# A second set of PSUM banks for every other unit in the last third of a fused RNN and mixture-of-experts kernel

## The chip, the cores and the metric

One Trainium2 chip, one core. The metric is the device time of one execution in microseconds (us), the median of the runs; lower is better. The engines are named as in the profile: PE (TensorE matmuls; PEld its weight loads), DVE (VectorE), ACT (ScalarE), POOL (GpSimd), SP (SyncE).

## The reference

Input `x` is 32 sequences x 256 steps x 128 features, all in fp32.

```
# block 1: gated recurrence, state of 16
xn  = layernorm(x) * ln_w + ln_b
u   = xn @ Ws.T + bs + xn @ Wi.T + bi
h_t = tanh(h_(t-1) @ A.T + u_t)                 # 256 steps, one after the other
x   = layernorm(x + (h @ Wo.T + bo) * sigmoid(xn @ Wg.T + bg) + x)

# block 2: 8 experts of width 176, best 2 of each token, and a shared expert
scores = softmax(x @ gate_w.T); idx = top2(scores + gate_b); w = scores[idx]
expert(v) = silu((v @ w1 + b1) * (v @ w3 + b3)) @ w2 + b2
y   = sum over the 2 chosen experts of w * expert_e(x)  +  shared_expert(x)
out = layernorm(x + y)
```

## The kernel before, in words

**Tiles and slots.** The 256 steps are cut into 16 tiles of 16 steps, 512 tokens each. Everything is laid out at build time on a line of slots n. Each engine walks the slots in order and issues what belongs to a slot, with semaphore waits in front; the slots fix only the order within each engine, not the time. Slots 0 to 255 hold one recurrence step each.

**Pages and units.** After block 1, each token's row is scattered by GpSimd (`scatter_in`, L578) into per-expert regions of a DRAM buffer `xs`. A page is 256 rows of one expert. There are 71 pages; pages 0 to 32 belong to a first table, 33 to 70 to a second. The shared expert's work is 32 half tiles of 256 tokens. Each page or half tile is a unit; there are 103 of them. From slot 250 on, one unit starts in each slot: three pages, then a shared half tile, and so on, up to unit 76; units 77 to 99 are pages alone; 100 to 102 are shared.

**One unit on the engines.** With DENSE pacing the order in each engine's queue is:

- SP loads the page's rows `xp` and its expert's weights `wp`.
- PE transposes the page (L1429, bank `pt`; shared half tiles need none), then writes `w3` into bank `p3` (`up_w3`, L1275), `w1` into `p1` (`up_w1`, L1280), and the last 48 columns of both into `ph` (`up_rest`, L1285).
- ACT copies the transpose (L698, xpT), then `t3a = p3 + bias` (L638), `t3b` from `ph` (L643), and, when both products are there, `hid = silu(z)` (L650).
- DVE multiplies: `za` from `p1` and `t3a` (L1078), `zb` from `ph` and `t3b` (L1083).
- PE's `down` (L1292, L1293) writes `hid @ w2` into bank `py`. It stands in PE's queue behind the next unit's three matmuls.
- DVE's `result` takes `py` out: to `yp` for a page (L1104), to `yb` for a shared half tile (L1099). It bumps `evacuated`. For a page it first waits until page j-5 has been scattered (5 `yp` buffers, `y_scattered`).
- POOL scatters `yp` in two indirect DMAs to DRAM `ys` (`scatter_out`, L585). In slots 274 to 290 these alternate in POOL's queue with the last tiles' `scatter_in`.

In slot n the queues read: PE: down(n-3), transpose, then w3, w1, rest of unit n-1. ACT: transpose copy, t3a, t3b, silu. DVE: result, za, zb. The text calls a unit by its number and not by its slot; unit 50 starts in slot 287.

**Waits of the banks.** w3 of u waits for `t3a_ready` of u-1, w1 for `za_ready` of u-1, rest for `zb_ready` of u-1, and down of u for `evacuated` of u-1 (and its own `hid_ready`).

**Sums.** From slot 319 the results are added up by tile: load from `ys`, add, layernorm, store. Tiles 0 to 5 are added on DVE alone, between the units. From tile 6 on, PE adds three quarters of a tile in PSUM (`last_sum`, L1333 to L1335), in turn in the banks `po = [pu0, pu1, pm, pt]`, behind the down of unit 101 and later. The recurrence's banks `pu0`, `pu1` and the gate's and logits' bank `pm` have no user between the end of the recurrence's work and these sums.

Of the kernel before, what the change touches and what calls it, by code (L numbers as in the profile page):

```python
# [6 lines left out]
def rnn_gate_moe_block(nc, x, Ws, bs, Wi, bi, Wo, bo, Wg, bg, ln_w, ln_b, A,  # L7
                       gate_w, gate_b, w1, b1, w3, b3, w2, b2, sw1, sb1, sw3, sb3, sw2, sb2, out):
    fp32, bf16, int32 = mybir.dt.float32, mybir.dt.bfloat16, mybir.dt.int32
    ALU, ACT, AX = mybir.AluOpType, mybir.ActivationFunctionType, mybir.AxisListType  # L10

    B, S, D = x.shape
    N = A.shape[0]
    E, _, H = w1.shape
    P = 128
# [3 lines left out]
    TILES = S // STEPS  # L19
# [9 lines left out]
    PAGE, HALF = 2 * P, 2  # L29
    PAGES = [-((E * (PAGE - 1) - 2 * TOK * EARLY) // PAGE)]  # L30
# [10 lines left out]
    W1A, W3A, WB, W2A, W2B, WIDE = 0, P, 2 * P, 3 * P, 4 * P, 5 * P  # L41
    BIAS = WB + REST
# [19 lines left out]
    GROUPS = [(0, 1), (2, 3), (4, 5), (6, 7), (8, 9), (10, 11), (12, 13), (14, 15)]  # L62
# [7 lines left out]
    RATE = {9: 0.5, 11: 2, 13: 2, 15: 2}  # L70

    PAD_AT, PAGES_FROM = 277, 250
    LOOK = 4
    NX, NW, NH, NY, NT, NE, NL, NG, NS, NP, NB = 10, 7, 3, 5, 5, 8, 5, 3, 3, 3, 4

# [53 lines left out]
    UNITS = lay_out_units()  # L129
    UNIT_AT = {unit[0]: u for u, unit in enumerate(UNITS)}  # L130
    SHARED_UNIT = {unit[2:4]: u for u, unit in enumerate(UNITS) if unit[1] == "shared"}
    UNIT_OF_PAGE = {unit[2]: u for u, unit in enumerate(UNITS) if unit[1] == "page"}
# [55 lines left out]
    def stage(what, n):  # L188
        return [u for u, slot in enumerate(SLOT) if slot[what] == n]
# [3 lines left out]

    def pages_at(what, n):
        return [(u, UNITS[u][2]) for u in stage(what, n) if UNITS[u][1] == "page"]

    def page_start(j):
        return UNITS[UNIT_OF_PAGE[j]][0]
# [3 lines left out]
    for j in range(sum(PAGES)):  # L202
        n = page_start(j) - LOOK
        if j >= NW:
# [39 lines left out]
    with ExitStack() as ctx:  # L244
# [86 lines left out]
        t3a, t3b = [sb(f"t3a{i}", [P, PAGE]) for i in range(2)], [sb(f"t3b{i}", [REST, PAGE]) for i in range(2)]  # L331
        z, hid = [sb(f"z{i}", [P, 2 * PAGE]) for i in range(2)], [sb(f"hid{i}", [P, 2 * PAGE]) for i in range(NH)]
# [11 lines left out]
        pu = [pb(f"pu{i}") for i in range(2)]  # L344
        pm = pb("pm")
        pt, p1, p3, ph, py = pb("pt"), pb("p1"), pb("p3"), pb("ph"), pb("py")
        po = [pu[0], pu[1], pm, pt]

        def transposer(k):
            return pt if k < LATE else pu[k % 2]  # L350
# [20 lines left out]
        v_ready, second_copied = sem("v_ready"), [sem(f"second_copied{i}") for i in range(NE)]  # L371
        half_kept = [sem(f"half_kept{i}") for i in range(NE)]
        x1T_ps, x1T_ready = sem("x1T_ps"), sem("x1T_ready")
        lg_ps, lg_ready, route_step, th_ready = sem("lg_ps"), sem("lg_ready"), sem("route_step"), sem("th_ready")
        held_ready, rank_ps, place_ready, gain_ready = sem("held_ready"), sem("rank_ps"), sem("place_ready"), sem("gain_ready")
        count_ps, table_step, table_ready = sem("count_ps"), sem("table_step"), sem("table_ready")
# [4 lines left out]
        xpT_ps, xpT_ready, w3_ps = sem("xpT_ps"), sem("xpT_ready"), sem("w3_ps")  # L381
        t3a_ready, t3b_ready = sem("t3a_ready"), sem("t3b_ready")
        za_ready, zb_ready, hid_ready, down_ps = sem("za_ready"), sem("zb_ready"), sem("hid_ready"), sem("down_ps")
        w1_ps, wb_ps = sem("w1_ps"), sem("wb_ps")
        evacuated, y_scattered = sem("evacuated"), [sem(f"y_scattered{i}") for i in range(NY)]
# [7 lines left out]
        def wait(eng, s, v):  # L393
            if v > 0:
                eng.wait_ge(s, v)
# [30 lines left out]
        TABLE, ROOT, THIRD = 23, 8, 0.375 ** 0.5  # L426
# [187 lines left out]
        def _(act):  # L614
# [15 lines left out]
            def bias_of(u, col, height, base=0):  # L630
                if UNITS[u][1] == "shared":
                    return weights[base:base + height, E, BIAS + col:BIAS + col + 1]
                return wp[UNITS[u][2] % NW][base:base + height, BIAS + col:BIAS + col + 1]

            def third_a(u):
                wait(act, za_ready, u - 1)
                act.wait_ge(w3_ps, u + 1)
                nc.scalar.activation(t3a[u % 2][:, :], p3[:, 0:PAGE], ACT.Identity, bias=bias_of(u, 1, P)).then_inc(t3a_ready, 1)  # L638

            def third_b(u):  # L640
                wait(act, zb_ready, u - 1)
# [73 lines left out]
        def _(v):  # L715
# [355 lines left out]
            def packed_of(u):  # L1071
                return weights[:, E, :] if UNITS[u][1] == "shared" else wp[UNITS[u][2] % NW][:, :]

            def gate_a(u):
                wait(v, hid_ready, u - 1)
                v.wait_ge(t3a_ready, u + 1)
                v.wait_ge(w1_ps, u + 1)
                nc.vector.scalar_tensor_tensor(out=z[u % 2][:, 0:PAGE], in0=p1[:, 0:PAGE], scalar=packed_of(u)[:, BIAS:BIAS + 1],  # L1078
                                               in1=t3a[u % 2][:, :], op0=ALU.add, op1=ALU.mult).then_inc(za_ready, 1)

            def gate_b(u):
# [4 lines left out]

            def result(u):
                v.wait_ge(down_ps, u + 1)
                y = py[:, 0:PAGE].rearrange("p (h d) -> p h d", h=HALF)
                if UNITS[u][1] == "shared":  # L1090
                    k, half = UNITS[u][2:4]
                    v.wait_ge(normed["mid"], k + 1)
                    qs = slice(half * HALF, (half + 1) * HALF)
                    if half == 1 and k >= APART:
                        v.wait_ge(half_kept[k % NE], 16 * kept_of(k))
                        own = yb[k][:, qs, :]
                    else:
                        own = x1_rows(k, 0)[:, qs, :]
                    tt(out=yb[k][:, qs, :], in0=y, in1=own, op=ALU.add).then_inc(evacuated, 1)  # L1099
                else:  # L1100
                    j = UNITS[u][2]
                    if j >= NY:
                        v.wait_ge(y_scattered[j % NY], page_done(j - NY))
                    tt(out=yp[j % NY][:, :, :], in0=y, in1=xp[j % NX][:, :, GAIN].unsqueeze(2).to_broadcast([P, HALF, D]),  # L1104
                       op=ALU.mult).then_inc(evacuated, 1)
# [109 lines left out]
        def _(pe):  # L1215
# [42 lines left out]
            def unit_of(u):  # L1258
# [2 lines left out]
                    return weights[:, E, :], x1T_half(a, g)  # L1261
                return wp[a % NW][:, :], xpT[a % NP][:, :]

            def up_w3(u):
                kind, a = UNITS[u][1:3]
                w, src = unit_of(u)
                if u == 0:
                    pe.wait_ge(biases_ready, 1)
                if kind == "shared":
                    pe.wait_ge(x1T_ready, a + 1)  # L1270
                else:
                    pe.wait_ge(wp_loaded[a % NW], 16 * (a // NW + 1))
                    pe.wait_ge(xpT_ready, a + 1)
                wait(pe, t3a_ready, u)
                nc.tensor.matmul(p3[:, 0:PAGE], w[:, W3A:W3A + P], src, start=True, stop=True).then_inc(w3_ps, 1)  # L1275

            def up_w1(u):
                w, src = unit_of(u)
                wait(pe, za_ready, u)
                nc.tensor.matmul(p1[:, 0:PAGE], w[:, W1A:W1A + P], src, start=True, stop=True).then_inc(w1_ps, 1)  # L1280

            def up_rest(u):
                w, src = unit_of(u)
# [2 lines left out]

            def down(u, h):
                w = unit_of(u)[0]
                wait(pe, evacuated, u)
                pe.wait_ge(hid_ready, u + 1)  # L1290
                o = py[:, h * D:(h + 1) * D]
                nc.tensor.matmul(o, hid[u % NH][:, h * P:(h + 1) * P], w[:, W2A:W2A + D], start=True, stop=False)  # L1292
                ins = nc.tensor.matmul(o, hid[u % NH][:, PAGE + h * P:PAGE + (h + 1) * P], w[:, W2B:W2B + D], start=False, stop=True)  # L1293
                if h == HALF - 1:
                    ins.then_inc(down_ps, 1)
# [25 lines left out]
            def last_sum(k):  # L1321
                i = k
                if i == SOON:
                    pe.wait_ge(v_ready, TILES)
                    pe.wait_ge(lg_ready, TILES)
                    pe.wait_ge(xpT_ready, sum(PAGES))
                    pe.wait_ge(table_ready, 2)
                    pe.wait_ge(x1T_ready, TILES)
                pe.wait_ge(yl_loaded[i % NL], 16 * (i // NL + 1))
                pe.wait_ge(evacuated, max(SHARED_UNIT[k, h] for h in range(HALF)) + 1)  # L1330
                wait(pe, normed["out"], i - 3)
                bank = po[i % 4][:, 0:FOLD * D].rearrange("p (q d) -> p q d", q=FOLD)
                nc.tensor.matmul(bank, ident[:, :], yl[i % NL][:, 0:FOLD, 0, :], start=True, stop=False)  # L1333
                nc.tensor.matmul(bank, ident[:, :], yl[i % NL][:, 0:FOLD, 1, :], start=False, stop=False)
                nc.tensor.matmul(bank, ident[:, :], yb[k][:, 0:FOLD, :], start=False, stop=True).then_inc(po_ps, 1)  # L1335

            first_down = SLOT[0]["down"]
            for n in range(BEGIN, END):
# [62 lines left out]
                if k is not None:  # L1401
# [3 lines left out]
                    for q in range(Q):  # L1405
                        ins = nc.tensor.matmul(pm[:, q * E:(q + 1) * E], x1T_half(k, q // HALF)[:, q % HALF * P:(q % HALF + 1) * P], gwT[:, :],  # L1406
                                               start=True, stop=True, skip_group_check=True)
# [55 lines left out]
```

## Time and profile before

| what | value |
|---|---|
| median of 3 runs | 517.06 us (516.9 to 523.76) |
| profiled execution | 517.55 us |
| its span, first to last instruction | 515.8 us |
| mean granted TensorE clock | 0.955 |
| busy: PE / PEld / DVE / ACT / POOL | 451.1 / 353.6 / 347.0 / 336.7 / 302.0 us |

The profiled execution's time is its span and 1.75 us around it. A busy share says how long an engine had an instruction in flight; matmuls are pipelined and their ends modelled, so a PE that is busy all the time can still be waiting a little between them.

### The profile page before, as it was taken

To read this page: it belongs to the slowest core of one execution; us is meant where nothing else is said; L and a number is where in the kernel's file an instruction comes from. 1 tells how busy PE (TensorE), PEld (TensorE's weight loads), DVE (VectorE), ACT (ScalarE), POOL (GpSimd) and SP (SyncE) were. 2 spreads that over 40 slices of the span, in tenths; PEclk is the share of its full clock that TensorE was granted. 3 is DMA by queue.
4 is the path that set the end of the run, shared out by engine and by line. 5 is a ranking of instruction groups with operands and counts; after the bars stand their busy time and mean duration, and the time that the engine had idled before them with its cause. 6 is when DMAs were issued, how large, how long until landed. Compare 5 with 4: busy or idle time off the path is not lost.

```text
span 515.8 us, 11180 instructions
## 1 busy us (share of the span) xinstructions
PE 451.1 (87%) x2842; PEld 353.6 (69%) x2842; DVE 347.0 (67%) x1562; ACT 336.7 (65%) x870; POOL 302.0 (59%) x331
## 2 busy tenths in 40 slices
PE   5879999999999988877898996899999998988691
PEld 3546766666666665666897875788888887777350
DVE  5454589898888989665757782345544568778772
ACT  3645777777777775464575764557677777777454
POOL 4100003777776775575677777777666577777232
PEclk9978999999999999799998998889999999999886
DMA  3663112333333222596465675567666588882472
GB/s 111 132 230 113 54 37 84 97 95 99 93 93 95 77 80 74 151 259 193 135 177 145 182 204 165 159 197 215 208 182 197 176 268 251 285 283 84 163 245 102
DMA packets 58228, 79.81 MB, mean 155 GB/s; under 512 B 11182, under 2 KB 37803, under 8 KB 58166
## 3 DMA queue, kind: packets, MB, share of 16 engines
q1 hardware_dynamic: 49516, 62.17, 41.7%
q0 software_dynamic: 8640, 16.93, 9.5%
q8 instruction: 24, 0.39, 0.3%
q14 instruction: 38, 0.31, 0.2%
q10 hardware_dynamic: 10, 0.00, 0.0%
HBM read 47.85 MB, written 25.84 MB: 143 GB/s over the span
## 4 chain that ended last, share of the span: by engine, by line
PE 48%; DVE 20%; issue 10%; POOL 9%; ACT 8%; SPq 2%; DMA 2%; ACTq 0%; DVEq 0%; POOLq 0%
PE py L1292 7%; PE p L1275 6%; PE py L1293 5%; PE pu L1347 5%; PE p L1280 5%; PE ph L1285 5%; POOL ys L585 4%; POOL xs L578 4%; PE pt L1429 2%; DVE z L1083 2%; PE pm L1406 2%; ACT hT L659 2%; DVE z L1078 2%; PE pu L1234 2%; ACT t3b L643 1%
## 5 line engine op out<-in xcount | busy, mean ns | idle before, releaser
L585 POOL DMA_INDIRECT ys<-yp,xp x142 | 145.0, 1021 | 58.6 <-issue 36.0
L578 POOL DMA_INDIRECT xs<-x,place_i x128 | 124.7, 974 | 58.9 <-issue 22.7
L659 ACT ACTIVATE hT<-pu,bu 16x32 f32<-16x32 f32 x256 | 78.7, 308 | 61.3 <-PE pu L1347 56.2
L650 ACT ACTIVATE hid<-z 128x512 f32<-128x512 f32 x103 | 64.7, 628 | 65.8 <-DVE z L1083 65.2
L1347 PEld LDWEIGHTS pu<-hT,aT 128*66 128x66 f32 x512 | 54.4, 141 | 58.0 <-ACT hT L659 52.9
L1347 PE MATMUL pu<-hT,aT 128*66 128x32 f32 x512 | 78.6, 241 | 11.9 <-ACT hT L659 11.7
L1078 DVE SCALAR_TENSOR_TENSOR z<-p,wp,t3a 128x256 f32<-128x256 f32 x71 | 34.3, 483 | 61.1 <-ACT t3a L638 54.5
L1292 PE MATMUL py<-wp,hid 128*128 128x128 f32 x284 | 59.2, 290 | 12.4 <-DVE yp L1104 9.7
L1292 PEld LDWEIGHTS py<-wp,hid 128*128 128x128 f32 x284 | 45.0, 192 | 27.9 <-DVE yp L1104 19.5
L1293 PE MATMUL py<-wp,hid 128*128 128x128 f32 x284 | 55.4, 277 | 0.0
L566 POOL TENSOR_TENSOR rstd_in<-ve_in,neghalf 128x4 f32<-128x4 f32 x16 | 16.4, 1027 | 66.3 <-DVE ve_in L793 66.2
L1275 PE MATMUL p<-xpT,wp 128*128 128x256 f32 x142 | 44.0, 393 | 0.0
L1293 PEld LDWEIGHTS py<-wp,hid 128*128 128x128 f32 x284 | 43.6, 194 | 0.0
L1280 PE MATMUL p<-xpT,wp 128*128 128x256 f32 x142 | 43.5, 389 | 0.0
L1285 PE MATMUL ph<-xpT,wp 128*128 128x256 f32 x142 | 43.3, 387 | 0.1
L643 ACT ACTIVATE t3b<-ph,wp 48x256 f32<-48x256 f32 x71 | 33.5, 471 | 8.8 <-PE ph L1285 7.3
L1104 DVE TENSOR_TENSOR yp<-py,xp 128x256 f32<-128x256 f32 x71 | 29.3, 413 | 13.9 <-DMA ys<-yp,xp 12.9
L1083 DVE SCALAR_TENSOR_TENSOR z<-ph,wp,t3b 48x256 f32<-48x256 f32 x71 | 33.7, 475 | 5.1 <-ACT t3b L643 4.8
L638 ACT ACTIVATE t3a<-p,wp 128x256 f32<-128x256 f32 x71 | 33.4, 470 | 3.5 <-PE p L1275 3.0
L1292 PE MATMUL py<-weights,hid 128*128 128x128 f32 x128 | 29.0, 311 | 7.3 <-DVE yp L1104 7.0
L698 ACT ACTIVATE xpT<-pt 128x256 f32<-128x256 f32 x71 | 27.2, 384 | 9.6 <-PE pt L1429 8.2
L625 ACT ACTIVATE xn<-xt,shift_in,rstd_in 128x128 f32<-128x128 f32 x64 | 30.3, 478 | 2.5 <-DVE shift_in L803 2.5
(272 smaller groups left out, 969.7 us busy)
## 6 DMA issues: line engine op xcount, KB each, us to landing
wp<-packed SPq DMA_DIRECT2D x71, 320.0 KB, 3.4
xp<-xs SPq DMA_DIRECT2D x71, 130.0 KB, 2.9
weights<-ys SPq DMA_DIRECT2D x16, 512.0 KB, 4.7
xt<-in_L_attn_x SPq DMA_DIRECT2D x16, 256.0 KB, 3.1
x<-x SPq DMA_DIRECT2D x16, 256.0 KB, 2.7
packed<-weights SPq DMA_DIRECT2D x1, 2560.0 KB, 8.6
ys<-yp,xp POOLq DMA_INDIRECT x142
yb<-x SPq DMA_DIRECT2D x16, 128.0 KB, 2.7
```

The source lines that it names most:

```text
L578: g.indirect_dma_start(out=xs[:, :], out_offset=bass.IndirectOffsetOnAxis(ap=place_i[b % NB][:, c, t * Q + q:t * Q + q + 1], axis=0), in_= ...
L585: g.indirect_dma_start(out=ys[:, :], out_offset=bass.IndirectOffsetOnAxis(ap=xp[j % NX][:, h, DEST:DEST + 1].bitcast(int32), axis=0), in_= ...
L650: nc.scalar.activation(hid[u % NH][:, :], z[u % 2][:, :], ACT.Silu).then_inc(hid_ready, 1)
L659: nc.scalar.activation(hT[k % 2][0:N, c], pu[k % 2][0:N, c], ACT.Tanh, bias=bu[:, 0:1]).then_inc(h_ready, 1)
L1078: nc.vector.scalar_tensor_tensor(out=z[u % 2][:, 0:PAGE], in0=p1[:, 0:PAGE], scalar=packed_of(u)[:, BIAS:BIAS + 1], in1=t3a[u % 2][:, :], ...
L1083: nc.vector.scalar_tensor_tensor(out=z[u % 2][0:REST, PAGE:2 * PAGE], in0=ph[0:REST, 0:PAGE], scalar=packed_of(u)[0:REST, BIAS + 2:BIAS + ...
L1275: nc.tensor.matmul(p3[:, 0:PAGE], w[:, W3A:W3A + P], src, start=True, stop=True).then_inc(w3_ps, 1)
L1280: nc.tensor.matmul(p1[:, 0:PAGE], w[:, W1A:W1A + P], src, start=True, stop=True).then_inc(w1_ps, 1)
L1285: nc.tensor.matmul(ph[:, 0:PAGE], w[:, WB:WB + P], src, start=True, stop=True).then_inc(wb_ps, 1)
L1292: nc.tensor.matmul(o, hid[u % NH][:, h * P:(h + 1) * P], w[:, W2A:W2A + D], start=True, stop=False)
L1293: ins = nc.tensor.matmul(o, hid[u % NH][:, PAGE + h * P:PAGE + (h + 1) * P], w[:, W2B:W2B + D], start=False, stop=True)
L1347: nc.tensor.matmul(pu[k % 2][0:NARROW, step_cols(t)], aT[:, :], before, start=False, stop=True, skip_group_check=True).then_inc(h_ps, 1)
```

## The change

From unit 44 (slot 281) to unit 98, every second unit (the set `SECOND`, 28 units) uses `pu0` for `p1`, `pu1` for `p3` and `pm` for `py`. `ph` and `pt` stay single. The matmuls' waits on `t3a_ready`, `za_ready` and `evacuated` now look at the unit before in the same bank, which is u-2 there. Unit 44 first waits, in `bank_left`, for all that used these banks before. The first PE sum waits for the last unit of `SECOND` in place of the old users. No slot and no order in any queue changes, nor does the number or the shape of any engine's instructions.

```
+    SWITCH = 280
+    TWO_BANKS = [u for u, unit in enumerate(UNITS) if SWITCH <= unit[0] <= UNITS[UNIT_OF_PAGE[sum(PAGES) - 1]][0]]
+    SECOND = set(TWO_BANKS[1::2])
+    def before_in_bank(u):
+        return max([v for v in range(u) if (v in SECOND) == (u in SECOND)], default=-1)
...
+        p1s, p3s, pys = (p1, pu[0]), (p3, pu[1]), (py, pm)
+        def of_unit(banks, u):
+            return banks[u in SECOND]
...
 (third_a, gate_a and result read of_unit(p3s, u), of_unit(p1s, u), of_unit(pys, u))
...
+            def bank_left(u):
+                if u == min(SECOND):
+                    pe.wait_ge(v_ready, TILES)
+                    pe.wait_ge(lg_ready, TILES)
+                    pe.wait_ge(x1T_ready, TILES)
+                    pe.wait_ge(place_ready, len(GROUPS))
+                    pe.wait_ge(table_step, TABLE + 1)
...
-                wait(pe, t3a_ready, u)
-                nc.tensor.matmul(p3[:, 0:PAGE], ...
+                bank_left(u)
+                wait(pe, t3a_ready, before_in_bank(u) + 1)
+                nc.tensor.matmul(of_unit(p3s, u)[:, 0:PAGE], ...
...
-                wait(pe, za_ready, u)
+                wait(pe, za_ready, before_in_bank(u) + 1)
...
-                wait(pe, evacuated, u)
+                wait(pe, evacuated, before_in_bank(u) + 1)
                 pe.wait_ge(hid_ready, u + 1)
-                o = py[:, h * D:(h + 1) * D]
+                o = of_unit(pys, u)[:, h * D:(h + 1) * D]
...
             def last_sum(k):
                 if i == SOON:
-                    pe.wait_ge(v_ready, TILES)
-                    pe.wait_ge(lg_ready, TILES)
                     pe.wait_ge(xpT_ready, sum(PAGES))
-                    pe.wait_ge(table_ready, 2)
-                    pe.wait_ge(x1T_ready, TILES)
+                    pe.wait_ge(t3a_ready, max(SECOND) + 1)
+                    pe.wait_ge(za_ready, max(SECOND) + 1)
+                    pe.wait_ge(evacuated, max(SECOND) + 1)
```

## Rows read from the trace of the kernel before

**Rows 1.** Busy time in three stretches: PE, PEld, DVE, ACT, POOL, clock, DMA, GB/s

```profile
336.00:345.00 9.00, 8.53 (x45) 7.84 (x46) 4.15 (x10) 4.27 (x9) 6.87 (x8) 0.81 0.67 190
345.00:423.00 78.00, 77.41 (x497) 67.51 (x497) 40.52 (x97) 56.84 (x121) 52.01 (x53) 1.00 0.69 205
423.00:478.00 55.00, 49.42 (x302) 41.16 (x300) 42.94 (x160) 40.84 (x89) 41.43 (x38) 1.00 0.71 228
```

**Rows 2.** Waits from 345 to 423 us: who for whom, us, times, longest

```profile
ACT hid L650 <- DVE z L1083: 19.4, 31, 0.6
...
PEld py L1292 <- DVE yp L1104: 3.5, 8, 0.5
```

**Rows 3.** Timeline of ACT, units 69 to 71: start, duration, [idle before <- releaser]

```profile
387.02 0.47 ACT L638 ACTIVATE t3a<-p,wp 128x256 f32<-128x256 f32 x1
...
389.26 0.38 ACT L698 ACTIVATE xpT<-pt 128x256 f32<-128x256 f32 x1
389.54 0.47 ACT L638 ACTIVATE t3a<-p,wp 128x256 f32<-128x256 f32 x1
...
391.13 0.63 ACT L650 ACTIVATE hid<-z 128x512 f32<-128x512 f32 x1 [0.62 <-DVE z L1083]
391.79 0.47 ACT L638 ACTIVATE t3a<-p,wp 128x256 f32<-128x256 f32 x1
```

**Rows 4.** Timeline of DVE, unit 70

```profile
390.10 0.48 DVE L1078 SCALAR_TENSOR_TENSOR z<-p,wp,t3a 128x256 f32<-128x256 f32 x1 [1.28 <-ACT t3a L638]
390.54 0.47 DVE L1083 SCALAR_TENSOR_TENSOR z<-ph,wp,t3b 48x256 f32<-48x256 f32 x1
```

**Rows 5.** Timeline of PE: w3 of units 69 to 72, and down of unit 70

```profile
385.67 0.60 PE L1275 MATMUL p<-xpT,wp 128*128 128x256 f32 x2
...
388.07 0.60 PE L1275 MATMUL p<-xpT,wp 128*128 128x256 f32 x2
...
390.35 0.60 PE L1275 MATMUL p<-xpT,wp 128*128 128x256 f32 x2
...
391.90 0.46 PE L1292 MATMUL py<-wp,hid 128*128 128x128 f32 x2
...
393.09 0.60 PE L1275 MATMUL p<-x1T,weights 128*128 128x256 f32 x2
```

**Rows 6.** Waits from 423 to 478 us

```profile
PEld py L1292 <- DVE yp L1104: 9.6, 12, 1.3
...
ACT t3b L643 <- PE ph L1285: 0.7, 2, 0.4
```

**Rows 7.** Tile ys, 312 to 345 us: POOL's idle time before its scatters, us, times

```profile
  issue: 4.9, 16
```

**Rows 8.** Timeline of POOL and DVE at the stall: a scatter's second half, and result(47)

```profile
333.29 0.99 POOL L585 DMA_INDIRECT ys<-yp,xp  x1 [0.30 <-issue]
...
335.99 0.42 DVE L1104 TENSOR_TENSOR yp<-py,xp 128x256 f32<-128x256 f32 x1 [3.78 <-DMA ys<-yp,xp]
```

**Rows 9.** Timeline of PE at the stall: rest of unit 49, down of unit 48

```profile
333.11 0.59 PE L1285 MATMUL ph<-xpT,wp 128*128 128x256 f32 x2
336.47 0.75 PE L1292 MATMUL py<-weights,hid 128*128 128x128 f32 x2 [2.76 <-DVE yp L1104]
```

**Rows 10.** Timeline of ACT behind the stall: silu(49), copy of a transpose, t3a, t3b and silu of unit 50

```profile
337.30 0.63 ACT L650 ACTIVATE hid<-z 128x512 f32<-128x512 f32 x1 [3.03 <-DVE z L1083]
338.96 0.38 ACT L698 ACTIVATE xpT<-pt 128x256 f32<-128x256 f32 x1 [1.03 <-PE pt L1429]
339.88 0.47 ACT L638 ACTIVATE t3a<-p,wp 128x256 f32<-128x256 f32 x1 [0.53 <-PE p L1275]
340.89 0.47 ACT L643 ACTIVATE t3b<-ph,wp 48x256 f32<-48x256 f32 x1 [0.54 <-PE ph L1285]
341.99 0.63 ACT L650 ACTIVATE hid<-z 128x512 f32<-128x512 f32 x1 [0.62 <-DVE z L1083]
```

**Rows 11.** SP's issue of page 33's load, behind the landing of page 23's scatter

```profile
341.89 0.34 SPq L490 DMA_DIRECT2D xp<-xs  x1
```

**Rows 12.** Timeline of DVE: result(50)

```profile
344.05 0.41 DVE L1104 TENSOR_TENSOR yp<-py,xp 128x256 f32<-128x256 f32 x1
```

**Rows 13.** Timeline of PE: the first matmul of two of the last sums

```profile
483.11 1.42 PE L1333 MATMUL pu<-weights,ident 128*128 128x384 f32 x2 [1.89 <-ACT xn L625]
...
500.59 0.81 PE L1333 MATMUL pm<-weights,ident 128*128 128x384 f32 x2
```

More of the change, by code:

```diff
@@ L637, in third_a @@
                 act.wait_ge(w3_ps, u + 1)
-                nc.scalar.activation(t3a[u % 2][:, :], p3[:, 0:PAGE], ACT.Identity, bias=bias_of(u, 1, P)).then_inc(t3a_ready, 1)
+                nc.scalar.activation(t3a[u % 2][:, :], of_unit(p3s, u)[:, 0:PAGE], ACT.Identity, bias=bias_of(u, 1, P)).then_inc(t3a_ready, 1)
             def third_b(u):
@@ L1077, in gate_a @@
                 v.wait_ge(w1_ps, u + 1)
-                nc.vector.scalar_tensor_tensor(out=z[u % 2][:, 0:PAGE], in0=p1[:, 0:PAGE], scalar=packed_of(u)[:, BIAS:BIAS + 1],
+                nc.vector.scalar_tensor_tensor(out=z[u % 2][:, 0:PAGE], in0=of_unit(p1s, u)[:, 0:PAGE], scalar=packed_of(u)[:, BIAS:BIAS + 1],
                                                in1=t3a[u % 2][:, :], op0=ALU.add, op1=ALU.mult).then_inc(za_ready, 1)
@@ L1088, in result @@
                 v.wait_ge(down_ps, u + 1)
-                y = py[:, 0:PAGE].rearrange("p (h d) -> p h d", h=HALF)
+                y = of_unit(pys, u)[:, 0:PAGE].rearrange("p (h d) -> p h d", h=HALF)
                 if UNITS[u][1] == "shared":
@@ L1273, in up_w3 @@
                     pe.wait_ge(xpT_ready, a + 1)
-                wait(pe, t3a_ready, u)
-                nc.tensor.matmul(p3[:, 0:PAGE], w[:, W3A:W3A + P], src, start=True, stop=True).then_inc(w3_ps, 1)
+                bank_left(u)
+                wait(pe, t3a_ready, before_in_bank(u) + 1)
+                nc.tensor.matmul(of_unit(p3s, u)[:, 0:PAGE], w[:, W3A:W3A + P], src, start=True, stop=True).then_inc(w3_ps, 1)
             def up_w1(u):
                 w, src = unit_of(u)
-                wait(pe, za_ready, u)
-                nc.tensor.matmul(p1[:, 0:PAGE], w[:, W1A:W1A + P], src, start=True, stop=True).then_inc(w1_ps, 1)
+                wait(pe, za_ready, before_in_bank(u) + 1)
+                nc.tensor.matmul(of_unit(p1s, u)[:, 0:PAGE], w[:, W1A:W1A + P], src, start=True, stop=True).then_inc(w1_ps, 1)
             def up_rest(u):
```

## The prediction

> **What bounds the kernel now.** I read the views in this order: busy time by stretch, who waited for whom in the stretches that the change touches, then the timeline of each engine over a few units, asking of each wait whether anything late came of it.
>
> By stretch, PE looks like the bound: 77.41 of 78 us busy from 345 to 423 us, where ACT has 56.84 and DVE 40.52, and the clock is at its full level [rows 1]. The list of waits puts nearly all of PE's idle time on DVE's `result`, ahead of `down` [rows 2, 6]. Read alone, this says that the shared bank `py` holds PE up and PE holds up the kernel.
>
> The timelines say otherwise. ACT starts t3a of unit 69 at 387.02, of 70 at 389.54 and of 71 at 391.79: 2.52 us for a unit with a transpose copy in front, 2.25 for one without [rows 3]. In all of 345 to 423 ACT's one wait worth listing is for `zb` ahead of silu: 31 times, 0.6 us each, once a unit [rows 2]. That wait doesn't come from PE: t3a of unit 70 runs 389.54 to 390.01, za starts at 390.10 behind it, zb at 390.54 right behind za, ends at 391.01, and silu starts at 391.13 [rows 3, 4]. So the pace is a ring in the order of ACT's queue: t3a, za, zb, silu, copy, t3a. Its round is 2.52 us, or 2.25 without a copy, and four units of the pattern take 3 x 2.52 + 2.25 = 9.81 us. No PSUM bank is in this ring: t3a waits for the unit's own w3, za for its own t3a and w1.
>
> PE follows with a small lead. w3 starts at 385.67, 388.07 and 390.35, rounds of 2.40 and 2.28, and then comes one of 2.74 [rows 5]; w3 of unit 70, started at 388.07 and 0.60 long with its pipeline, is over 0.87 us before its t3a at 389.54. The long round is the one with the wait ahead of `down(70)` at 391.90. The view names DVE's `result` for it. The silu of the same unit runs until 391.13 + 0.63 = 391.76 [rows 3], and down needs it too, so I take it as the real releaser: it is 0.14 us before the matmul, and no second bank moves it. PE is faster than the ring and waits for it once in four units.
>
> **The change part by part.**
>
> *Waits of w3 and w1 on the unit before.* They become waits on u-2. In the steady stretch both are met when PE gets there, since PE reaches w3(u) after down(u-2), which needed silu(u-2), which lies behind t3a and za of u-2 and, by the ring, just about those of u-1. Gain in 345 to 423: 0. What hides it is PE's lead of about 0.9 us.
>
> *Wait of down on the result of the unit before.* In 345 to 423 PE stands 3.5 us in 8 waits there [rows 2]; by the reading above these are silu's. Even if all were the bank's, ACT wouldn't start earlier. Gain 0.
>
> From 423 to 478 DVE also adds the early tiles, `result` comes late, and PE stands 9.6 us in 12 waits [rows 6]. These are real waits on the bank, but most fit in PE's lead: what reaches ACT is t3b waiting for PE, 0.7 us, 2 times [rows 6]. With two banks those 2 downs go ahead once their silu is done, earlier by more than the 0.3 and 0.4 that ACT lost. Gain 0.7 us; lower end 0, upper end 1.0, should za and zb have been late by PE as well.
>
> *The restart behind the stall at 336 us.* Here the change does something. POOL is busy without a break but for its 0.30 us between instructions (4.9 us over 16 [rows 7]), as scatters of block 1's last tiles stand between those of the pages. `result(47)` needs page 21's scatter, whose second half POOL starts at 333.29; it lands 2.7 us on, and DVE goes ahead at 335.99, after 3.78 us of idling [rows 8]. DVE has za(49) and zb(49) queued behind it. PE ended unit 49's matmuls at 333.11 + 0.59 = 333.70 and then stands for `down(48)` until 336.47, as that needs `evacuated` of 47 [rows 9]. Behind it in PE's queue are down(48) (8 instructions), a transpose, and w3, w1, rest of 50. ACT pays: silu(49) starts at 337.30, the copy waits 1.03 us for the transpose, t3a(50) another 0.53 for w3, t3b(50) 0.54 for rest, and silu(50) starts at 341.99 [rows 10], 4.69 us after silu(49) where the ring needs 2.52.
>
> With the change, down(48) needs `evacuated` of 46 alone, and 48's silu, both past. From 333.70 PE then does down, transpose, w3 and w1, less than one round of 2.40 [rows 5], and is through before 336.1. `rest(50)` still waits, as `ph` is single, for zb(49), which ends just before silu(49) at 337.30; with the 0.59 of rows 9 it is over by 337.9, at half clock by 338.5. DVE's 335.99 is pinned by POOL, and so are za, zb and silu of 49. But t3a(50) then starts at 337.30 + 0.65 (silu) + 0.28 (copy) = 338.23, t3b(50) at 338.73, behind rest, and silu(50) at 337.30 + 2.52 = 339.82. Gain 4.69 - 2.52 = **2.17 us**.
>
> Does it survive? What is late next is a landing: `result(50)` (page 28) needs page 23's scatter. SP waits for the same landing to load page 33 and gets away at 341.89 [rows 11], so it can't be later than that. `result(50)` starts at 344.05 now [rows 12] and would at 344.05 - 2.17 = 341.88. It just fits. Behind it the ring leaves room: POOL needs 2 x 1.29 = 2.58 us per page, 7.7 us for the three pages of a pattern of 9.81. Bounds: 2.17 if it fits, about 1 if landings come a microsecond later or the clock stays down for a while (below), 0 at the low end.
>
> *The earlier stalls of this kind* give PE the same head start, but DVE stops again at 335.99 for POOL, which isn't faster. Gain 0, hidden under POOL's queue.
>
> *`bank_left`*: five waits in front of w3(44), once, all for work of slots up to 274. The nearest price is the 0.3 us of an issue gap; until 336 PE stands again and again behind POOL's landings, which covers it. Cost 0, up to 0.3 without that cover. *The first sum's waits*: four for five, on units whose results were out before the down ahead of it. 0. *The banks read by ACT and DVE*: same shape and size, 0.
>
> **Sum.** -2.17 - 0.7 = -2.9 us on the profiled execution: 517.55 - 2.9 = 514.7, its span 515.8 - 2.9 = 512.9. It lies 0.5 above the median, so the median goes from 517.06 to **514.2**, 0.6% faster. From the restart on, the whole remaining program is shifted by that.
>
> **The rivals.**
>
> *A. PE is the bound, as the busy shares and the waits say.* Then the removed waits count in full: 3.5 + 9.6 [rows 2, 6] + 2.8 [rows 9] = 15.9 us, giving 517.06 - 15.9 = 501.2. For it: 99% busy PE. Against it: rounds of 2.28 and 2.40 in PE against 2.52 in ACT, with no ACT wait for PE. The Trainium skill, in Perfetto Trace Analysis, section Optimizing Tensor Performance, says that independent matmul groups should rotate through PSUM banks so that one's evacuation overlaps the next; by that rule this rival would be the likely one. Chance 0.03.
>
> *B. The restart's gain is mostly lost*, as landings (page 22 to 24) come later in a changed mix of transfers, or as PE is at the half level behind its idle time. The clock is 0.81 on the mean from 336 to 345 [rows 1], which is 9 x 0.19 x 2 = 3.4 us at 1.2 GHz. In 3.4 us at that level PE gets 1.7 us less done, of which its lead takes up 0.9 at most. Left: 2.17 - 0.8 = 1.4 down to 0.5, or 1.0 in the middle, plus 0.7: 515.4. Chance 0.2.
>
> *C. No change:* the lead doesn't arise, say because down waits for something else that is late. 517.0. Chance 0.1.
>
> *D. Slower, by the clock.* PE now runs ahead and then idles in other places. If its gaps join up to one long enough for the clock to fall in the shift of the last sums, a sum there has three pairs of matmuls of 1.42 us in place of 0.81, as the ones begun at 483.11 and 500.59 show [rows 13]. Each more sum at half level costs 3 x 0.61 = 1.8 us, and it decides from the second on: 514.2 + 2 x 1.8 = 517.8; with three, 519.6. Against it: through 345 to 478 the clock is at 1.00 [rows 1] though PE stood 13 us in short waits, and the change shortens those. The Trainium skill, in TensorE: Matmul & The Clock Gate, section A second HAM failure mode, tells of a kernel in which cycling through PSUM banks left PE with short gaps and an oscillating clock. That rule speaks against this change; rows 1 don't bear it out for gaps like these. Chance 0.07.
>
> **How the numbers follow.** Forecast 0.6, A 0.03, B 0.2, C 0.1, D 0.07. The forecast's own range is 513.3 to 514.9 by the bounds of the 0.7 and of the clock in the last sums; the sum begun at 483.11 is at the half level already, and losing that drop would give 1.8 us more, 512.4. B and C reach to 517.3. So 512.4 to 517.3, leaving out A, D and the tails of the rest. About 2% is what a measurement of this kernel can tell from no change; 2% faster is 506.7, which only A gives (0.03), and 2% slower is 527.4, which D reaches only at many times its price (0.01).
>
> **What would show it.** Right: t3a rounds of 2.52 and 2.25 unchanged from 345 to 423; PE's longest wait still once in four units; silu(50) 2.5 us after silu(49); DVE still leaving its stall at about 336; ACT's waits for PE gone from 423 to 478 while PE's waits for `result` there nearly vanish. Wrong: ACT rounds under 2.5 (then A), `result(50)` with a wait for a scatter of its own (B), a third drop of the clock among the last sums (D).

## The result and the profile after

| | before | after |
|---|---|---|
| median of 20 runs | 517.06 us (515.96 to 523.76) | 514.86 us (513.24 to 518.4) |
| profiled execution | 517.55 us | 516.03 us |
| its span | 515.8 us | 514.3 us |
| mean granted clock | 0.955 | 0.961 |

The ratio is 0.9951, with a 95% interval of 0.9934 to 0.9968: 0.5% faster, 2.5 us with 1.7 to 3.4 around it (the two medians are 2.2 us apart). Forecast were 514.2 us and 2.9 us of gain.

The same stretches as in [rows 1], of the kernel after:

```profile
336.00:345.00 9.00, 6.72 (x41) 5.28 (x40) 4.16 (x11) 5.00 (x11) 6.86 (x8) 1.00 0.64 179
345.00:423.00 78.00, 77.43 (x496) 67.94 (x495) 41.31 (x100) 56.46 (x120) 53.34 (x55) 1.00 0.72 212
423.00:478.00 55.00, 52.40 (x306) 41.20 (x305) 42.80 (x160) 40.25 (x89) 38.87 (x37) 1.00 0.69 226
```

From 345 to 423 us nothing has moved. The first stretch shows the change: PE is less busy there than in [rows 1], as it has done much of that work before, and the clock is at its full level (1.00), where it was 0.81 on the mean.

The list of waits from 345 to 423 us, beside [rows 2] (line numbers of the kernel after: t3a L651, t3b L656, silu L663, copy L711, za L1091, zb L1096, result L1112 and L1117, w3 L1298, w1 L1303, rest L1308, down L1315 and L1316, transpose L1451):

```profile
ACT hid L663 <- DVE z L1096: 20.0, 32, 0.6
...
PEld pm L1315 <- DVE yp L1117: 2.8, 6, 0.5
```

And from 423 to 478 us, beside [rows 6]:

```profile
PEld py L1315 <- DVE yp L1117: 3.0, 6, 1.0
```

PE's waits for results fell from 9.6 to 3.0 us, and no wait of ACT's t3b for PE is listed there any more.

The timeline of ACT behind the stall, beside [rows 10]:

```profile
338.61 0.63 ACT L663 ACTIVATE hid<-z 128x512 f32<-128x512 f32 x1 [3.20 <-DVE z L1096]
339.26 0.38 ACT L711 ACTIVATE xpT<-pt 128x256 f32<-128x256 f32 x1
339.54 0.47 ACT L651 ACTIVATE t3a<-pu,wp 128x256 f32<-128x256 f32 x1
340.03 0.47 ACT L656 ACTIVATE t3b<-ph,wp 48x256 f32<-48x256 f32 x1
341.13 0.63 ACT L663 ACTIVATE hid<-z 128x512 f32<-128x512 f32 x1 [0.62 <-DVE z L1096]
```

The three waits for PE between silu(49) and silu(50) are gone; 341.13 - 338.61 = 2.52 us, where it was 4.69. PE at the same place, beside [rows 9]:

```profile
334.29 0.46 PE L1315 MATMUL pm<-weights,hid 128*128 128x128 f32 x2
...
335.47 0.60 PE L1298 MATMUL pu<-xpT,wp 128*128 128x256 f32 x2
335.90 0.59 PE L1303 MATMUL pu<-xpT,wp 128*128 128x256 f32 x2
338.55 0.70 PE L1308 MATMUL ph<-xpT,wp 128*128 128x256 f32 x2 [2.05 <-DVE z L1096]
```

down(48), w3(50) and w1(50) run before the stall ends, and PE stands ahead of rest(50) only. POOL and DVE, beside [rows 8]:

```profile
334.36 0.99 POOL L598 DMA_INDIRECT ys<-yp,xp  x1 [0.30 <-issue]
...
337.29 0.42 DVE L1117 TENSOR_TENSOR yp<-py,xp 128x256 f32<-128x256 f32 x1 [3.90 <-DMA ys<-yp,xp]
```

The stall ends 2.9 us after POOL's instruction started (2.7 before), and at 337.29 in place of 335.99. Of these 1.3 us, 1.1 have their source ahead of the change: t3a of unit 43, the last before any second bank, starts at 311.54 where it was 310.43. The other 0.2 us are the longer landing. In the eight traces of this study whose code is the same up to there it lies between 309.3 and 315.1 us, so single spans can't be compared to a microsecond, and the steps below are measured as distances within one trace:

| distance | before | after |
|---|---|---|
| silu(49) to silu(50) | 4.69 | 2.52 |
| silu(49) to t3a(52) | 7.88 | 5.70 |
| t3a(52) to t3a(76) | 58.97 | 58.90 |
| t3a(77) to t3a(84) | 17.67 | 17.66 |
| t3a(84) to t3a(102) | 50.44 | 49.74 |
| t3a(102) to the end of the span | 41.0 | 41.2 |

The restart gives 2.18, the late stretch 0.70, the rest nothing: 2.9 us. The profiled span shows 1.5 of it, as 1.3 us were lost up to the end of the stall and 0.2 behind t3a(102). A gain or a cost ahead of the stall (the earlier stalls, `bank_left`) can't be told: from t3a(43) to result(47) takes 25.56 us before and 25.75 after, and between 23.6 and 26.1 in those eight traces.

### The profile page after: what moved, and what is told of

Read it like the earlier page. It is cut to its first block and busy times, and to the rows that moved or that the text cites. A ratio compares the mean times of both kernels' runs of the same rounds, so it can differ in the third digit from the quotient of the medians.

```text
span 514.3 us, 11179 instructions
## 1 busy us (share of the span) xinstructions
PE 449.9 (87%) x2842; PEld 350.8 (68%) x2842; DVE 346.4 (67%) x1562; ACT 335.8 (65%) x870; POOL 299.7 (58%) x331
## 5 line engine op out<-in xcount | busy, mean ns | idle before, releaser
L598 POOL DMA_INDIRECT ys<-yp,xp x142 | 143.0, 1007 | 59.4 <-issue 37.6
L663 ACT ACTIVATE hid<-z 128x512 f32<-128x512 f32 x103 | 64.7, 628 | 68.3 <-DVE z L1096 68.3
L1091 DVE SCALAR_TENSOR_TENSOR z<-p,wp,t3a 128x256 f32<-128x256 f32 x52 | 25.1, 483 | 41.6 <-ACT t3a L651 36.0
L1315 PE MATMUL py<-wp,hid 128*128 128x128 f32 x208 | 43.5, 291 | 7.9 <-DVE yp L1117 5.0
L1308 PE MATMUL ph<-xpT,wp 128*128 128x256 f32 x142 | 43.6, 389 | 6.2 <-DVE z L1096 6.1
L1315 PEld LDWEIGHTS py<-wp,hid 128*128 128x128 f32 x208 | 33.4, 194 | 18.2 <-DVE yp L1117 8.9
L1316 PE MATMUL py<-wp,hid 128*128 128x128 f32 x208 | 40.8, 279 | 0.0
L656 ACT ACTIVATE t3b<-ph,wp 48x256 f32<-48x256 f32 x71 | 33.4, 471 | 7.0 <-PE ph L1308 5.2
L1096 DVE SCALAR_TENSOR_TENSOR z<-ph,wp,t3b 48x256 f32<-48x256 f32 x71 | 33.8, 475 | 3.7 <-ACT t3b L656 3.5
L1308 PEld LDWEIGHTS ph<-xpT,wp 128*128 128x128 f32 x142 | 26.3, 192 | 13.1 <-DVE z L1096 9.4
L711 ACT ACTIVATE xpT<-pt 128x256 f32<-128x256 f32 x71 | 27.2, 383 | 9.3 <-PE pt L1451 7.9
L1451 PE MATMUL pt<-ident,xp 128*128 128x128 f32 x142 | 28.8, 286 | 5.1 <-issue 3.2
L1298 PE MATMUL p<-xpT,wp 128*128 128x256 f32 x104 | 32.8, 398 | 0.0
L1316 PEld LDWEIGHTS py<-wp,hid 128*128 128x128 f32 x208 | 32.1, 195 | 0.0
L1303 PE MATMUL p<-xpT,wp 128*128 128x256 f32 x104 | 31.9, 389 | 0.0
L1117 DVE TENSOR_TENSOR yp<-py,xp 128x256 f32<-128x256 f32 x52 | 21.5, 413 | 13.7 <-DMA ys<-yp,xp 12.8
```

The lines of the kernel that those rows point to most:

```text
L598: g.indirect_dma_start(out=ys[:, :], out_offset=bass.IndirectOffsetOnAxis(ap=xp[j % NX][:, h, DEST:DEST + 1].bitcast(int32), axis=0), in_= ...
L663: nc.scalar.activation(hid[u % NH][:, :], z[u % 2][:, :], ACT.Silu).then_inc(hid_ready, 1)
L1096: nc.vector.scalar_tensor_tensor(out=z[u % 2][0:REST, PAGE:2 * PAGE], in0=ph[0:REST, 0:PAGE], scalar=packed_of(u)[0:REST, BIAS + 2:BIAS + ...
L1298: nc.tensor.matmul(of_unit(p3s, u)[:, 0:PAGE], w[:, W3A:W3A + P], src, start=True, stop=True).then_inc(w3_ps, 1)
L1303: nc.tensor.matmul(of_unit(p1s, u)[:, 0:PAGE], w[:, W1A:W1A + P], src, start=True, stop=True).then_inc(w1_ps, 1)
L1308: nc.tensor.matmul(ph[:, 0:PAGE], w[:, WB:WB + P], src, start=True, stop=True).then_inc(wb_ps, 1)
```

## The experiments

Two sorts: parts of the change alone, and kernels in which PE's or ACT's share of a unit is made shorter or put in another order. Ratios are to the kernel before, which was run beside each kernel on the same chip (medians of 517.8 to 518.3 us there, so a median below isn't to be set against 517.06), with 95% intervals.

**The second bank for down alone.**

```
-        p1s, p3s, pys = (p1, pu[0]), (p3, pu[1]), (py, pm)
+        p1s, p3s, pys = (p1, p1), (p3, p3), (py, pm)
-                wait(pe, t3a_ready, before_in_bank(u) + 1)
+                wait(pe, t3a_ready, u)
-                wait(pe, za_ready, before_in_bank(u) + 1)
+                wait(pe, za_ready, u)
```

> The change with the second bank for down's output alone (py and pm); p1 and p3 stay single and their matmuls wait for the unit before. Theory (all of the gain comes from down not waiting for the result before it): the whole gain stays, 0.995 of before, silu(49) to silu(50) about 2.5 us, ACT's waits for PE between 423 and 478 us gone. Rival (the up banks carry part of it, as w3 and w1 of unit 50 must be ready early): w1(50) now waits for za(49) together with rest(50), so some 0.4 us of the restart would come back, and the ratio would be near 0.998.

Measured: 514.44 us, 0.9948 (0.9925 to 0.9972). By the ratio the whole gain stays, and t3a(84) to t3a(102) is 49.73 us, the full late part. The restart isn't whole: silu(49) to t3a(52) takes 6.61 us, against 5.70 with all banks and 7.88 with none. The timeline of PE and ACT there:

```profile
335.24 1.22 PE L1303 MATMUL p<-xpT,wp 128*128 128x256 f32 x2 [2.09 <-DVE z L1091]
335.68 0.63 ACT L663 ACTIVATE hid<-z 128x512 f32<-128x512 f32 x1 [3.20 <-DVE z L1096]
336.25 1.06 PE L1308 MATMUL ph<-xpT,wp 128*128 128x256 f32 x2
...
337.40 0.47 ACT L656 ACTIVATE t3b<-ph,wp 48x256 f32<-48x256 f32 x1 [0.32 <-PE ph L1308]
```

w1(50) now stands for za(49), and w1 and rest follow it at the half level of the clock (1.22 and 1.06 us in place of 0.59), so t3b(50) waits again, and so do t3a(51) and t3b(51), 0.27 and 0.39 us. The restart is 0.9 us longer than with all banks, a part that the ratio can't resolve. But the trace after had no half level there, so these 0.9 us can't be put down to the up banks alone: at the full level w1(50), started at 335.24, and rest(50) some 0.43 us behind it would be over by 336.3, ahead of the 337.1 at which ACT can begin t3b(50) (an estimate from these rows). So neither the theory's 0 nor the rival's 0.4 us is settled.

**The second banks for w3 and w1 alone.**

```
-        p1s, p3s, pys = (p1, pu[0]), (p3, pu[1]), (py, pm)
+        p1s, p3s, pys = (p1, pu[0]), (p3, pu[1]), (py, py)
-                wait(pe, evacuated, before_in_bank(u) + 1)
+                wait(pe, evacuated, u)
```

> The change with the second banks for w3 and w1 alone (p3 and pu1, p1 and pu0); py stays single and down waits for the result of the unit before. Theory: no gain, 1.000 of before; silu(49) to silu(50) stays near 4.7 us, PE still waits 9 to 10 us for results between 423 and 478 us. Rival (up banks matter): part of the 0.995 is here.

Measured: 518.11 us, 1.0002 (0.9983 to 1.002). Silu(49) to silu(50) is 4.59 us, t3a(84) to t3a(102) 50.45, and the waits from 423 to 478 are those of [rows 6]:

```profile
PEld py L1315 <- DVE yp L1117: 9.6, 12, 1.3
...
ACT t3b L656 <- PE ph L1308: 0.7, 2, 0.4
```

The up banks give nothing while down is held. Whether they add something once it is free isn't shown.

**Only the restart's units, or only the later ones.**

```
-    SECOND = set(TWO_BANKS[1::2])
+    SECOND = set(u for u in TWO_BANKS[1::2] if u < 57)     # the first run
+    SECOND = set(u for u in TWO_BANKS[1::2] if u > 57)     # the second
```

> The change with second banks for units 44 to 56 alone. Theory: the restart's part, -2.2 us, 0.996 of before; the two waits of t3b for PE after 423 us are back. Rival (the gain is made in the late stretch where DVE adds the sums, and what the restart gives is lost again at POOL's scatters): near 1.000.

> The change with second banks for units 58 to 98 alone. Theory: the late part, -0.7 us, 0.9987 of before; silu(49) to silu(50) stays near 4.7 us. Rival (late stretch carries the gain): 0.995 to 0.996.

Measured: 515.33 us, 0.9942 (0.9922 to 0.9961) for units 44 to 56; 518.47 us, 0.9992 (0.997 to 1.0015) for the later ones. In the first trace silu(49) to t3a(52) takes 5.70 us and t3a(84) to t3a(102) 50.41; in the second 7.88 and 49.77. Each part is in its own place at its own size. The late part of 0.7 us is 0.14%, within the interval of its run: it is shown by the traces and not by the times.

The mean granted clock goes with the restart's part. Over the executions of these runs it is 0.966 for the kernel after, 0.965 with down's bank alone and 0.968 with the restart's units alone, but 0.957 with the up banks alone, 0.952 with the later units alone, and 0.957 for the kernel before beside them. A step from 0.957 to 0.965 is 2 x 0.008 x 516 = 8 us less at the half level (an estimate). So the kernels that gain also spend less time there. How much of the measured 2.5 us hangs on that isn't shown by the times.

**PE with less to do.** In the kernel before, down's second matmul is left out from unit 50 on.

```
-                nc.tensor.matmul(o, hid[u % NH][:, h * P:(h + 1) * P], w[:, W2A:W2A + D], start=True, stop=False)
-                ins = nc.tensor.matmul(o, hid[u % NH][:, PAGE + h * P:...], w[:, W2B:W2B + D], start=False, stop=True)
+                ins = nc.tensor.matmul(o, hid[u % NH][:, h * P:(h + 1) * P], w[:, W2A:W2A + D], start=True, stop=(u >= 50))
+                if u < 50:
+                    ins = nc.tensor.matmul(o, hid[u % NH][:, PAGE + h * P:...], w[:, W2B:W2B + D], start=False, stop=True)
```

> The kernel before, with the second matmul of down (the 48 last hidden columns and the bias of w2) left out from unit 50 on, so PE has 0.44 us less per unit and the output lacks that part. Theory (ACT's ring sets the pace): rounds of t3a stay 2.52 and 2.25 us from 345 to 423 us; only what PE holds up goes, at most 1.1 us in all, 0.998 of before. Rival A (PE is the bound): 53 units x 0.44 = 23 us, 0.955.

Measured: 517.22 us, 0.9969 (0.9942 to 0.9995). ACT's timeline in the steady stretch:

```profile
370.93 0.47 ACT L638 ACTIVATE t3a<-p,wp 128x256 f32<-128x256 f32 x1
...
373.17 0.47 ACT L638 ACTIVATE t3a<-p,wp 128x256 f32<-128x256 f32 x1
...
375.70 0.47 ACT L638 ACTIVATE t3a<-p,weights 128x256 f32<-128x256 f32 x1
```

Rounds of 2.24 and 2.53, as before, though PE lost 0.44 us of its 2.40 in each unit; t3a(52) to t3a(76) is 58.90 us. t3a(84) to t3a(102) is 49.73 against 49.74 in the kernel after: the second banks give in the late stretch as much as there is to be had from PE. This run refutes rival A.

It gained more than the 1.1 us that the theory allowed (1.6 us by the ratio), and its trace shows where, at the restart. Up to rest(50) PE has the same instructions there as in the kernel before, down(48), transpose, w3, w1 and rest, with single banks. But no half level falls on them (the clock is 1.00 in the 9 us behind the stall), and w3(50) takes 0.60 us where it took 1.06 in the kernel before:

```profile
338.72 1.06 PE L1275 MATMUL p<-xpT,wp 128*128 128x256 f32 x2
```

and in this run, the stretch behind the stall and the timeline of PE and ACT:

```profile
338.70:347.70 9.00, 8.46 (x52) 7.23 (x52) 5.06 (x13) 5.38 (x11) 6.87 (x8) 1.00 0.69 187
339.19 0.49 PE L1292 MATMUL py<-weights,hid 128*128 128x128 f32 x2 [2.57 <-DVE yp L1104]
340.03 0.63 ACT L650 ACTIVATE hid<-z 128x512 f32<-128x512 f32 x1 [2.80 <-DVE z L1083]
340.40 0.60 PE L1275 MATMUL p<-xpT,wp 128*128 128x256 f32 x2
343.06 0.63 ACT L650 ACTIVATE hid<-z 128x512 f32<-128x512 f32 x1 [0.62 <-DVE z L1083]
```

Silu(49) to silu(50) is 3.03 us with single banks at the full level, 4.69 at the half level, and 2.52 in the trace after, at the full level. So of the restart's 2.17 us, 1.66 are what the half level cost PE's queue behind the stall, and 0.51 what that queue costs at the full level. This rests on a single trace without the half level. The four others with a single `py` bank at the restart, silu in its old place and the half level behind the stall (before, up banks alone, later units alone, shorter silu) agree, with 4.6 to 4.7 us.

**ACT with less to do.** In the kernel before, silu covers 256 of 512 columns from unit 50 on.

```
-                nc.scalar.activation(hid[u % NH][:, :], z[u % 2][:, :], ACT.Silu)
+                w = PAGE if u >= 50 else 2 * PAGE
+                nc.scalar.activation(hid[u % NH][:, 0:w], z[u % 2][:, 0:w], ACT.Silu)
```

> The kernel before, with silu over 256 of 512 columns from unit 50 on; the narrow half of hid keeps what it held, so the output isn't the reference's. ACT's step is some 0.2 us shorter. Theory: the ring's rounds fall from 2.52 and 2.25 to about 2.35 and 2.1, and PE with 2.40 and 2.16 becomes the bound: four units in about 9.4 instead of 9.8 us, in all -5 to -7 us, 0.988. Rival A: no change, 1.000.

Measured: 512.18 us, 0.9876 (0.9838 to 0.9914).

```profile
370.63 0.42 ACT L651 ACTIVATE hid<-z 128x256 f32<-128x256 f32 x1 [0.62 <-DVE z L1084]
371.07 0.47 ACT L638 ACTIVATE t3a<-p,wp 128x256 f32<-128x256 f32 x1
...
373.54 0.47 ACT L638 ACTIVATE t3a<-p,weights 128x256 f32<-128x256 f32 x1
...
375.94 0.47 ACT L638 ACTIVATE t3a<-p,wp 128x256 f32<-128x256 f32 x1
```

Silu is 0.21 us shorter and the rounds with a copy fall to 2.47 and 2.40, four units to 9.4 us, t3a(52) to t3a(76) to 56.45. It is ACT's time that counts, until PE's own 2.40 is reached: the ring alone would give 2.31, and no wait of PE is listed from 345 to 423 us. Rival A had no change here.

**Silu one slot later, with single and with two banks.** The copy of the next transpose then stands in the time in which ACT waits for zb.

```
-    DENSE = dict(zip(STAGES, (0, 0, 1, 1, 1, 1, 1, 1, 1, 1, 3, 3, 3, 4)))
+    DENSE = dict(zip(STAGES, (0, 0, 1, 1, 1, 1, 1, 1, 1, 2, 3, 3, 3, 4)))
```

> The kernel before (single banks), with silu one slot later for all units of the dense pace, so that in ACT's queue the next unit's transpose copy stands between t3b and silu, in the time in which ACT waits for zb. Theory: the ring's round with a copy falls from 2.52 towards 2.25; PE with 2.40 takes over, -3 to -6 us, 0.991. Rival: down comes later behind the later silu, and with the single py bank PE's waits for it and for the result before eat the gain: 1.000.

> The kernel with two banks, with silu one slot later, as in the run before. Theory: both gains add, as PE is now the bound and the second bank takes its waits for results away: -6 to -9 us, 0.985 of before. Rival (the bank gives only the restart's and the late part, as before): exactly 2.5 us under the run with silu later and single banks.

Measured: 517.01 us, 0.9978 (0.9951 to 1.0004) with single banks, 511.9 us, 0.9864 (0.9822 to 0.9906) with two. The theory of the ring's rounds failed: two of three rounds with a copy rise to 2.57 us in both, and four units take 9.89. ACT's timeline of the second shows why:

```profile
414.29 0.46 ACT L651 ACTIVATE t3a<-pu,wp 128x256 f32<-128x256 f32 x1
414.77 0.47 ACT L656 ACTIVATE t3b<-ph,wp 48x256 f32<-48x256 f32 x1
415.91 0.38 ACT L711 ACTIVATE xpT<-pt 128x256 f32<-128x256 f32 x1 [0.67 <-PE pt L1451]
416.32 0.63 ACT L663 ACTIVATE hid<-z 128x512 f32<-128x512 f32 x1
```

The wait for zb has become a wait for the transpose, which stands in PE's queue behind a down that waits for the silu before. The gain that there is comes from elsewhere: in the late stretch t3a(84) to t3a(102) takes 48.38 us with single banks and 45.96 with two, against 50.44 and 49.74 in the kernels before and after. Here the second banks are worth 2.4 us, not 0.7.

The restart is worth less than from silu to silu it seems (2.11 against 3.31 us), as silu(49) isn't at the same distance from the stall in the two kernels, and with two banks ACT waits for PE again behind silu(50), where the half level falls on w3(51):

```profile
339.86 0.63 ACT L663 ACTIVATE hid<-z 128x512 f32<-128x512 f32 x1 [0.62 <-DVE z L1096]
340.30 1.06 PE L1298 MATMUL p<-xpT,wp 128*128 128x256 f32 x2
341.45 0.47 ACT L651 ACTIVATE t3a<-p,wp 128x256 f32<-128x256 f32 x1 [0.97 <-PE p L1298]
342.70 0.47 ACT L656 ACTIVATE t3b<-ph,wp 48x256 f32<-48x256 f32 x1 [0.78 <-PE ph L1308]
```

From the end of the stall, the start of result(47), to t3a(52) it is 9.11 us with single banks and 8.27 with two, 0.8 apart; in the kernels before and after it was 9.19 and 7.02. Over all, two banks against single ones are 5.1 us apart in the medians, of which these 0.8 and 2.4 are seen in the traces; the remainder is within what the two intervals allow. The theory's 0.985 was about met, but by the late stretch and not by the rounds.

**The transpose ahead of down in PE's queue,** from slot 285 on, with the later silu.

```
-                for u in units_at(n, "down", "down_too"):       # at the head of the slot
+                for u in units_at(n, "down", "down_too") if n < 285 else []:
...
                 for u, j in pages_at("T", n):
                     ...
+                for u in units_at(n, "down", "down_too") if n >= 285 else []:
```

> The kernel with two banks and the later silu, with the page's transpose ahead of down in PE's queue from slot 285 on, so that ACT's copy doesn't wait for a down that waits for silu. Theory (that loop, silu to down to transpose to copy to silu, sets the rounds of 2.57 us of the two runs before): rounds fall to PE's own 2.40 and 2.16, four units in 9.4 instead of 9.9 us, -5 us against the run without it, 0.977 of before. Rival (ACT or DVE binds next, at 2.5 us or so): no more than -1 us, 0.985.

> The same with single banks. Theory (once PE is the bound, its waits for the result before count in full): rounds between those of the two-bank run and 2.57, the restart's 2 us and 3 us or more of the late stretch are lost against two banks: 5 us or more slower than it, 0.988 of before. Rival (the bank's part stays at the 2.9 us of the forecast): 0.983.

Measured: 510.52 us, 0.9877 (0.9797 to 0.9958) with two banks; 511.98 us, 0.9897 (0.9862 to 0.9931) with single ones. The stretches of the first:

```profile
345.00:423.00 78.00, 78.00 (x517) 71.59 (x516) 46.56 (x111) 59.27 (x126) 54.39 (x56) 1.00 0.72 216
423.00:470.00 47.00, 44.86 (x279) 38.02 (x277) 39.05 (x146) 37.78 (x82) 36.49 (x35) 1.00 0.75 251
```

and its list of waits from 345 to 423:

```profile
ACT t3b L657 <- PE ph L1309: 7.7, 25, 0.3
```

Now PE is the bound: 78.00 of 78 us busy, ACT waits for its matmuls 25 times, four units take 9.41 us, and t3a(52) to t3a(76) is 56.56 us against 59.33 without the reordering and 58.90 in the kernel after. Yet the second banks are worth nothing in that stretch even so, 56.56 against 56.55 us with single banks: result(u-1) is out in time there. They count at the restart, by 0.9 us (7.67 against 8.53 from result(47) to t3a(52), with the clock at 0.81 behind the stall in both), and in the late stretch (46.45 against 47.63). The two theories behind this pair held for the rounds and overrated the rest: the gain over the run without the reordering was to be 5 us, and 510.52 against 511.9 with such intervals isn't told from nothing by the times, though the traces show 4.1 us, in t3a(52) to t3a(76) and t3a(77) to t3a(84) together; and two banks against single ones were to be 5 us apart and are 1.5 in the medians. The kernel with two banks and the later silu (0.9864) is faster than the kernels before and after. The one with the transpose ahead as well (0.9877) is faster than the kernel before, but its interval reaches to 0.9958, into that of the kernel after, and the two aren't told apart.

## Why the prediction was right

- **ACT's ring is the bound of the steady stretch.** Held: rounds of 2.52 and 2.24 us unchanged by the change, unchanged by 0.44 us less work on PE in each unit, and shortened at once by a shorter silu. Perfetto Trace Analysis, section Optimizing Tensor Performance, in the Trainium skill, advises to rotate matmul groups through PSUM banks; here that was worth 0 us in the 78 of the steady stretch, even in the kernel where PE was the bound.
- **The wait ahead of down(70) is silu's.** Held. In the kernel after, down(70) needs the result of unit 68, which DVE started at 387.50, and not that of 69. It waits as before, and the list still names DVE:

```profile
387.50 0.41 DVE L1112 TENSOR_TENSOR yb<-pm,yb 128x256 f32<-128x256 f32 x1
...
390.21 0.63 ACT L663 ACTIVATE hid<-z 128x512 f32<-128x512 f32 x1 [0.62 <-DVE z L1096]
...
390.96 0.30 PEld L1315 LDWEIGHTS pm<-wp,hid 128*128 128x128 f32 x2 [0.47 <-DVE yp L1117]
```

  Silu ends at 390.84, 0.12 us before the load of the weights starts. The same holds for every wait ahead of a down between 345 and 470 us in that trace: silu's end lies 0.11 or 0.12 us before the load, the needed result's at least 1.7 us. So of the 3.0 us that the list still has from 423 us on none is the bank's, and "nearly vanish" was right. In the kernel before, the loads of eight downs in that stretch start 0.05 us behind the result, so these waits were real, as forecast. From 345 to 423 us the reading had two exceptions, units 81 and 82, whose downs also start 0.05 us behind the result; ACT lost nothing by them.
- **The restart, 2.17 us.** 2.17 measured from silu to silu, 2.18 up to t3a(52). The landing that was late next left just enough room, as worked out: SP gets away behind it at 342.74, and result(50) starts at 343.19 without a wait. The mechanism, PE's lead, is the one that was forecast. But the sum took the 4.69 us of the kernel before as the price of the queue behind the stall, and 1.66 of them are the half level's, as the half down shows. The prediction used the 0.81 of [rows 1] only against its gain, in rival B. That the measured distance is 2.17 to the hundredth has luck in it: no half level fell on the restart of the trace after.
- **The late part, 0.7 us.** 0.70 measured, with both of ACT's waits gone.
- **Waits of w3 and w1: gain 0.** True alone (1.0002). Beside the freed down it is open: without the up banks the restart was 0.9 us longer, in a trace in which the clock was down too. The prediction's account of the restart had both in it and didn't split them.
- **The clock (rivals B and D).** The half level that lay on the restart in [rows 1] didn't come in the trace after, where PE's idle time is cut in two. The cut alone doesn't keep it away: it came with all second banks too, in the two kernels with the later silu (0.81 in the 9 us behind the stall), and with down's bank alone, and it stayed away with single banks in the half down. So rival B's mechanism is real, and it was the draw of the execution, or something not studied, that kept it out of the trace after. Among the last sums there is one drop fewer than before, where the sum begun at 483.11 and the pairs from 490.49 on were slow. First the kernel before, then the one after:

```profile
490.49 1.49 PE L1335 MATMUL pu<-yb,ident 128*128 128x384 f32 x2
```

```profile
481.45 0.88 PE L1355 MATMUL pu<-weights,ident 128*128 128x384 f32 x2 [1.90 <-ACT xn L638]
...
487.29 0.88 PE L1355 MATMUL pu<-weights,ident 128*128 128x384 f32 x2 [3.67 <-ACT x1r L638]
...
490.34 1.47 PE L1355 MATMUL pm<-weights,ident 128*128 128x384 f32 x2
```

  Yet the end of the span, from t3a(102) on, took 41.2 us against 41.0, as PE stood longer for ACT ahead of 487.29. The 1.8 us that the prediction gave for each sum at the half level, in rival D and at the low end of its range, didn't come out here. TensorE: Matmul & The Clock Gate, section A second HAM failure mode, in the Trainium skill, tells of a kernel in which cycling through PSUM banks made the clock oscillate; from 336 to 478 us the clock stayed at 1.00, so the trace doesn't bear that out here.
- **Rival A**, chance 0.03, is refuted by the half down. Of its 15.9 us of waits, the late stretch's fell by 6.6 us and the restart's 2.8 became one of 2.05 behind w1(50), and 2.9 us came out.

## What to carry to other kernels

A bubble on a busy engine is worth what it makes late on the engine that sets the pace. Before adding buffers for it, lay the rounds of both engines side by side (here 2.40 and 2.52 us) and look for waits of the pacing engine for the other one: there were 0.7 us of them, and one restart. Where a stall comes from outside, let the queues behind it run ahead as far as they can; that was most of the gain. Before pricing such a stall, look at which level of the clock the rows behind it were taken: here 1.66 of 2.17 us were the half level's. And the worth of a buffer belongs to a kernel: with silu one slot later the same banks gave 2.4 us in the late stretch, not 0.7.

## What the runs showed of the hardware

- The profile put a wait for two semaphores down to a DVE instruction whose needed count had been reached 3 us before; comparing the end of the other candidate with the start of the waiting instruction (0.12 us) settled it.
- The same piece of PE's queue, from the start of down(48) to the end of rest(50), took 2.67 us at the full level (half down) and 4.32 where the half level fell on them (kernel before).
- After 2.09 us without matmuls ahead of w1(50), PE went on at the half level in the run with down's bank alone (1.22 us for a pair that takes 0.59). After 2.05 us ahead of rest(50) it went on at the full level in the trace after, and after 2.57 us ahead of down(48) in the half down (0.60 for w3(50)). The length of the gap alone doesn't decide; why was not studied.
